# A gated layer and a state-space layer, written as one program

## The chip, the cores and the metric

The kernel runs on one core of a Trainium2 chip. Its engines are TensorE (PE), VectorE (DVE), ScalarE (ACT), GpSimd (POOL) and SyncE (SP, which here only issues DMAs). The metric is the device time of one execution in microseconds, lower is better. Three runs of the kernel before have a median of 1828.38 us (1827.24 to 1828.49).

## The reference, cut to what matters

A network of four layers on 4 x 512 tokens of 128 channels; ahead of every mixer and feed-forward part (but the first) the stream x is replaced by its norm ("post-norm"), and each part adds to x. The change concerns the gated feed-forward part of layer 0 and the state-space part of layer 1, with the norm between them:

```
gated part, per token (weights ternary, each output with its own scale):
  g = silu(x W1) * (x W2)            128 -> 512
  g = gelu(g H1); g = gelu(g H2)     512 -> 512, twice
  x = x + g W3                       512 -> 128
norm: x = (x - mean(x)) / sqrt(var(x) + 1e-5)
state-space part, per batch of 512 tokens:
  xn = norm(x) scaled; xp = xn Wp + b; u = softplus of two branches of xp (summed later)
  per branch: delta = softplus((u Wdr) Wdt + b);  B, C = u Wbc   (16 states)
  for each of the 16 states: h[t] = exp(delta A) h[t-1] + delta u B[t];  y += C[t] h[t]
  x = 2 x + (y + u D) * silu(xp)
```

## The kernel before

Everything stands transposed: channels on the 128 partitions, tokens in the free dimension, x in one tile xT of 128 x 2048. A batch is 512 columns. A program is a list of stages (STAGES); each stage opens a block in which every engine has its own written-out queue, joined by semaphores (`wait(engine, flag, count)`), and the next stage's block starts when all engines have ended this one. There is no planner: the order within an engine is the order of the code.

`gated_mlp_stage` (L886) starts with `layernorm_stage` on all four batches, during which SP fetches the weights. Then per batch: `up` (8 products, two by two, with silu on ACT and the gate's product on DVE), `first` (4 groups of 4 products, a gelu after each group), `second` (the same), and the output (4 products into the first hidden bank), which DVE adds to xT. PE's order is up(0), then first(i), up(i + 1), second and out(i). The hidden products use four PSUM banks, up another four. `first` waits for the add of the batch before (L943), since the output sits in its bank, and the output waits for all four gelus (L949). Silu and Gelu lie in two tables of ACT, which loads one when the function changes.

`ssm_stage` (L1034) again starts with `layernorm_stage` on all batches, with `wide_range`: Ln from one table and Exp from another (L137, L143). Then batch 0 is prepared (`prepare(0, s)` for the 18 steps s on PE, ACT and POOL, one chain: square, variance, root, xn, xp, two branches, softplus, rank, delta, the B and C rows in three bf16 parts, which SP's DMAs place, gate, delta and du). All its products go through one PSUM bank, `prep`. Then 64 pairs (4 batches x 16 states): per pair PE spreads B and C to all channels (`spread_b`, `spread_c`), ACT copies B (`keep_b`) and makes the decays (`decays`, dA), POOL the input (`inputs`, dbu), DVE the scan (L1427) and its product with C (hc), and PE adds it up in y. `steps(k)` spreads the preparation of batches 1 to 3 over the pairs, at most two steps a pair at the start and one after that. Step 17 makes a doubled copy of x; at a batch's end `add_gated` on POOL writes x.

Of the kernel before, what the change touches and what calls it, by code (L numbers as in the profile page):

```python
# [14 lines left out]
B = 4  # L15
# [868 lines left out]


def gated_mlp_stage(core, A, xT):  # L886
    nc = core.nc
    w_loaded = core.flag("f0_w_loaded")
    hidden_loaded = core.flag("f0_hidden_loaded")
    up_ready = core.flag("f0_up")  # L890
    silu_ready = core.flag("f0_silu")
    gated_ready = core.flag("f0_gated")
    hid1_ready = core.flag("f0_hid1")
    gelu1_ready = core.flag("f0_gelu1")
    hid2_ready = core.flag("f0_hid2")
    gelu2_ready = core.flag("f0_gelu2")
    out_ready = core.flag("f0_out")
    added = core.flag("f0_added")
    with ExitStack() as mem:
        w12 = core.sb(mem, "f0_w12", [C, 2, HID])  # L900
        wh = core.sb(mem, "f0_wh", [P, 2, HT, HID])
        w3 = core.sb(mem, "f0_w3", [P, HT, C])
        scales = core.sb(mem, "f0_scales", [P, 4 * HT + 1])

        def load_weights(sp):
            sp.dma_start(w12[:, :, :], A["f0_w12"]).then_inc(w_loaded, 16)
            sp.dma_start(scales[:, :], A["f0_scales"]).then_inc(w_loaded, 16)
            sp.dma_start(wh[:, :, :, :], A["f0_wh"]).then_inc(hidden_loaded, 16)
            sp.dma_start(w3[:, :, :], A["f0_w3"]).then_inc(hidden_loaded, 16)

        layernorm_stage(core, xT, "f0_ln", prefetch=load_weights)
        silu = core.sb(mem, "f0_silu_sb", [P, 2, N])
        gated = core.sb(mem, "f0_gated_sb", [P, HT, N])
        hid1 = core.sb(mem, "f0_hid1_sb", [P, HT, N])
        hid2 = core.sb(mem, "f0_hid2_sb", [P, HT, N])
        up_ps = [core.ps(mem, f"f0_up_ps{n}", [P, N]) for n in range(4)]
        hid_ps = [core.ps(mem, f"f0_hid_ps{n}", [P, N]) for n in range(HT)]
        block = mem.enter_context(core.block())

        def scale(n, m=0):  # L920
            return scales[:, n * HT + m:n * HT + m + 1]

        @block.tensor
        def _(pe):
            def up(i):
                for m in range(HT):

                    wait(pe, gated_ready, HT * i + max(m - 1, 0))
                    for n in range(2):
                        last = nc.tensor.matmul(up_ps[2 * (m % 2) + n][:, :], w12[:, n, m * P:(m + 1) * P],  # L930
                                                xT[:, cols(i)], start=True, stop=True)
                    last.then_inc(up_ready, 1)

            def hidden(layer, src, ready):
                for m in range(HT):
                    for k in range(HT):
                        last = nc.tensor.matmul(hid_ps[m][:, :], wh[:, layer, k, m * P:(m + 1) * P], src[:, k, :],
                                                start=(k == 0), stop=(k == HT - 1))
                    last.then_inc(ready, 1)

            def first(i):
                wait(pe, gated_ready, HT * (i + 1))
                wait(pe, added, i)  # L943
                hidden(0, gated, hid1_ready)

            def second_and_out(i):
                wait(pe, gelu1_ready, HT * (i + 1))
                hidden(1, hid1, hid2_ready)
# [49 lines left out]
        def _(dve):  # L998
# [18 lines left out]
            add(B - 1)  # L1017

BRANCHES = 2
STATES = 16
DT_RANK = 64
# [2149 lines left out]
```

## Time and profile before

| | |
|---|---|
| median of three runs | 1828.38 us |
| profiled execution | 1827.19 us, span 1825.3 us, mean granted clock 0.92 |
| busy in the span | PE 83%, DVE 57%, ACT 51%, POOL 22% |
| gated layer's products | 335.83 to 501.22 us |
| norm ahead of the state-space layer | 501.5 to 514.1 us |
| preparation of batch 0, to the first scan | 514.4 to 560.42 us |
| 64 pairs | 560.42 to 806.2 us |

The span runs from the first to the last instruction; the run's time is 1.9 us longer. A matmul of fp32 is recorded as two passes, so 16 products appear as x32. PEld is TensorE's load of weights, which runs beside PE. In an answer in order of time, neighbours of one kind are merged into one row, the bracket at its end is the idle time of the engine before it and what ended it. A granted clock of 1.00 is 2.4 GHz, 0.50 is 1.2 GHz.

### The profile page before, as it was taken

Reading aid. Unit: us, or ns where it says so; the run is one execution under the profiler, and the core shown is the slowest. Engines: PE = TensorE matmul, PEld = TensorE weight load, DVE = VectorE, ACT = ScalarE, POOL = GpSimd, SP = SyncE. Lnnn points to the kernel's source line nnn. Section 1 sums busy time; section 2 is a strip of 40 time slices with the busy share of each in tenths; the row PEclk is TensorE's granted clock in tenths of the full one; section 3 lists DMA queues with packets and bytes.
Section 4 is the critical chain, followed back from the end, with each engine's and each line's share of the span. In section 5 each row is a group of like instructions: output and inputs, shape, how many; then the busy total and the mean of one; then the engine's idle time right before and its main releaser. Section 6 shows DMA issues by size and latency. Waiting matters only on the chain. (4 is left out here: it accounts for less than half of the span.)

```text
span 1825.3 us, 21788 instructions
## 1 busy us (share of the span) xinstructions
PE 1520.8 (83%) x7296; PEld 653.7 (36%) x7296; DVE 1046.5 (57%) x2212; ACT 922.1 (51%) x1576; POOL 410.6 (22%) x370
## 2 busy tenths in 40 slices
PE   4699999899956989769899981495699997899998
PEld 1244444344312333234334430393122223344443
DVE  8577774110005999967677748553688843533332
ACT  4866666422156888541066751133277774344333
POOL 4101100000017988720022210372111200100000
PEclk7799999999967999999899995697599998999999
DMA  5112110100010000010111164003311203000000
GB/s 146 45 28 63 54 28 2 64 1 0 0 26 5 5 5 5 1 44 1 23 24 25 24 275 149 16 19 99 92 51 54 67 6 114 1 0 0 0 1 23
DMA packets 52111, 72.26 MB, mean 40 GB/s; under 512 B 11457, under 2 KB 44505, under 8 KB 50246
## 3 DMA queue, kind: packets, MB, share of 16 engines
q1 hardware_dynamic: 49958, 69.20, 12.4%
q0 software_dynamic: 2048, 1.73, 0.5%
q8 instruction: 58, 0.95, 0.2%
q14 instruction: 47, 0.39, 0.1%
HBM read 48.29 MB, written 18.12 MB: 36 GB/s over the span
## 5 line engine op out<-in xcount | busy, mean ns | idle before, releaser
L654 ACT ACTIVATE a_probs_sb<-a_t_ps 128x512 f32<-128x512 f32 x512 | 286.6, 596 | 128.6 <-PE a_t_ps L535 72.3
L745 DVE CUSTOM_DVE_ANT_0 a_biased<-a_s_ps,a_bias 128x512 f32<-128x512 f32 x256 | 166.2, 686 | 67.8 <-issue 67.7
L531 PE MATMUL a_t_ps<-a_stack 126*128 126x512 bf16 (+1 forms) x512 | 169.0, 394 | 30.1 <-DMA a_stack<-a_least_parts 11.7
L512 PE MATMUL a_s_ps<-a_stack 96*128 96x512 bf16 (+1 forms) x512 | 155.1, 410 | 39.7 <-DMA a_stack<-a_stacks 25.6
L1427 DVE TENSOR_TENSOR_SCAN s_h<-s_dA,s_dbu 128x1024 f32<-128x1024 f32 x64 | 146.6, 2291 | 52.1 <-POOL s_dbu L1392 44.3
L752 DVE TENSOR_REDUCE a_least_sb<-a_s_ps 128x2 f32<-128x1024 f32 x128 | 152.7, 1221 | 32.9 <-PE a_s_ps L512 32.7
L1392 POOL TENSOR_TENSOR s_dbu<-s_du,s_bs 128x1024 f32<-128x1024 f32 x64 | 152.4, 2394 | 28.0 <-DVE s_h L1427 27.3
L2777 ACT ACTIVATE c_hid<-c_up_ps,c_b 128x512 f32<-128x512 f32 x128 | 87.6, 687 | 128.8 <-PE c_up_ps L2694 125.5
L2901 DVE TENSOR_TENSOR c_hid<-c_hid,c_g_ps 128x2048 f32<-128x2048 f32 x32 | 73.1, 2287 | 126.9 <-PE c_g_ps L2712 126.9
L550 PE MATMUL a_o_ps<-a_probs_sb,a_vpad 128*16 128x512 f32 x1024 | 138.6, 615 | 0.2 <-ACT a_probs_sb L654 0.2
L1232 PE MATMUL s_y_ps<-s_hc,ident 128*128 128x512 f32 x256 | 120.5, 592 | 1.3 <-DVE s_hc L1434 1.3
L2694 PE MATMUL c_up_ps<-xT,c_w 128*128 128x512 f32 x256 | 117.0, 601 | 0.0
L2723 PE MATMUL c_y_ps<-c_hid,c_w 128*128 128x512 f32 x256 | 115.7, 593 | 1.3 <-DVE c_hid L2901 1.3
L1838 ACT ACTIVATE q_probs_sb<-q_s_ps,q_most_sb 128x512 f32<-128x512 f32 x128 | 86.6, 683 | 45.8 <-DVE q_most_sb L1916 45.0
L512 PEld LDWEIGHTS a_s_ps<-a_stack 96*128 96x128 bf16 (+1 forms) x512 | 37.8, 97 | 176.5 <-DVE a_least_sb L745 59.2
L1327 ACT ACTIVATE s_dA<-s_delta,s_decay 128x1022 f32<-128x1022 f32 x64 | 71.4, 1116 | 55.4 <-DVE s_h L1427 53.8
L1916 DVE TENSOR_REDUCE q_most_sb<-q_s_ps 128x2 f32<-128x1024 f32 x64 | 77.4, 1222 | 27.1 <-PE q_s_ps L1784 27.0
L535 PE MATMUL a_t_ps<-a_steps,a_slopes_diag 128*128 128x128 bf16 x768 | 85.6, 220 | 0.0
L535 PEld LDWEIGHTS a_t_ps<-a_steps,a_slopes_diag 128*128 128x128 bf16 x768 | 65.2, 98 | 54.9 <-issue 1.6
L1434 DVE TENSOR_TENSOR s_hc<-s_c_ps,s_h 128x1024 f32<-128x1024 f32 x64 | 78.4, 1225 | 7.4 <-PE s_c_ps L1220 5.4
L839 POOL CAST a_least_parts<-a_least_turned 16x128 bf16<-16x128 f32 x32 | 8.9, 279 | 322.7 <-ACT a_least_turned L648 322.7
L531 PEld LDWEIGHTS a_t_ps<-a_stack 126*128 126x128 bf16 (+1 forms) x512 | 43.8, 97 | 83.0 <-ACT a_probs_sb L654 48.7
(449 smaller groups left out, 2520.8 us busy)
## 6 DMA issues: line engine op xcount, KB each, us to landing
x_wu<-in_x_wu SPq DMA_DIRECT2D x2, 4096.0 KB, 18.6
a_stacks<-a_p SPq DMA_DIRECT2D x16, 384.0 KB, 3.1
a_stack<-a_stacks SPq DMA_DIRECT2D x32, 192.0 KB, 3.9
a_stack<-a_stacks SPq DMA_DIRECT2D x64, 96.0 KB, 2.4
a_stacks<-a_p SPq DMA_DIRECT2D x16, 256.0 KB, 2.5
q_q<-q_q SPq DMA_DIRECT2D x32, 128.0 KB, 2.3
x_wd<-in_x_wd SPq DMA_DIRECT2D x2, 2048.0 KB, 33.5
a_rope<-in_a_rope SPq DMA_DIRECT2D x2, 1024.0 KB, 5.5
```

Of the source, the lines that this page charges most:

```text
L512: made = nc.tensor.matmul(s_ps[:, 2 * (x % 2) + e, :], operand(0, k, pair, e, SCORE_ROWS)[:, t * P:(t + 1) * P], operand(1, k, pair, e, SC ...
L531: last = nc.tensor.matmul(out, operand(1, k, pair, e, TURNED_ROWS)[:, t * P:(t + 1) * P], operand(0, k, pair, e, TURNED_ROWS), start=True, ...
L535: last = nc.tensor.matmul(out[:, t * P:(t + 1) * P], slopes_diag[:, r, h, :], steps_table[:, :], start=False, stop=(r == 2))
L550: last = nc.tensor.matmul(o_ps[h * VPAD:h * VPAD + VWIDE, :], vpad[:, i % 2, t, g * GROUP + h, :], probs[:, y % PROB_RING, h % 2, :], star ...
L654: nc.scalar.activation(probs[:, y % PROB_RING, e, :], bank("turned", y, e), ACT.Exp, scale=-1.0).then_inc(probs_ready, 1)
L745: nc.vector.tensor_tensor_reduce(out=biased[:, e, :], in0=s_ps[:, 2 * (x % 2) + e, :], in1=bias[:, h, at:at + N], scale=1.0, scalar=3.0e38 ...
L752: nc.vector.tensor_reduce(least[:, k % 2, both], s_ps[:, 2 * (x % 2):2 * (x % 2) + 2, :], axis=AX.X, op=ALU.min).then_inc(least_ready, 1)
L1232: last = nc.tensor.matmul(y_ps[:, :], core.ident[:, :], hc[:, p % 2, r, :], start=False, stop=(n == STATES - 1 and r == BRANCHES - 1))
L1392: nc.gpsimd.tensor_tensor(dbu[:, p % IN_RING, :, :], du[:, i % 2, :, :], bs[:, p % B_RING, :, :], ALU.mult).then_inc(input_ready, 1)
L1427: nc.vector.tensor_tensor_scan(h[:, k % 2, :, :].rearrange("p r t -> p (r t)"), dA[:, :, :].rearrange("p r t -> p (r t)"), dbu[:, k % IN_R ...
L2694: nc.tensor.matmul(up_ps[up_use(n, m) % UP_BANKS][:, :], w1[:, e, m * P:(m + 1) * P], xT[:, cols(i)], start=True, stop=True).then_inc(up_r ...
L2723: last = nc.tensor.matmul(y_ps[:, :], w2[:, e, k, :], hid[:, n % HID_RING, k, :], start=(e == 0 and k == 0), stop=(e == E - 1 and k == CH_ ...
```

## The change

The two stages become one, `gated_and_ssm_stage`, in one block with one `layernorm_stage` ahead (the gated layer's), during which SP fetches the weights of both (4 and 8 DMAs).

The gated products keep their order, but with two hidden banks used in turn (`hid_ps`), and a bank of the output's own. Behind each group of PE comes `beside(q)`, q counting the groups of batch i (12 i + m in `first`, 12 i + 4 + m in up(i + 1), 12 i + 8 + m in `second`). It holds: the product for the bias (q 8), the norm's centre and variance of batches 0 to 2 (q 12, 14; 32, 34; 36, 38), the steps of batch 0's preparation (`SIDE`, q 22 to 39) and its first B product (q 46). The norm of batches 0 to 2 goes: centre on PE, copy to SBUF on DVE, square on ACT, variance on PE, copy on DVE, Ln and Exp on ACT with a table each, product on DVE. Batch 3's norm is put into the preparation of batch 2 (steps 6, 7, 8, 11), with squares and product on POOL and the copy on ACT. Batch 0's square moves to POOL, its gate's `below` to step 3, its doubled copy behind the first pair's decays. The Silu, Gelu, logarithm and preparation functions of ACT are written out as one list. The gated layer's tiles share memory with the scans' (gated with bs, hid1 with h, hid2 with hc), the PSUM banks with dA, b_ps, c_ps and y_ps; so DVE waits for the last gelu before it clears dA, and adds batch 3's output to xT after the first scan.

```diff
+BIAS_AT = 8
+CENTRE_AT = (12, 32, 36)
+VARIANCE_AT = (14, 34, 38)
+SIDE = {22: 1, 25: 3, 26: 4, 27: 5, 34: 9, 35: 10, 36: 11, 37: 12, 38: 13, 39: 14}
+FIRST_B_AT = 46
+LAST_CENTRE, LAST_SQUARE, LAST_ROOT, LAST_NORM = 6, 7, 8, 11
...
+            def first(i):
+                wait(pe, gated_ready, HT * (i + 1))
+                for m in range(HT):
+                    wait(pe, gelu1_ready, HT * i + m - 1 if m >= 2 else 0)
+                    for k in range(HT):
+                        last = nc.tensor.matmul(hid_ps[m % 2], wh[:, 0, k, m * P:(m + 1) * P], gated[:, k, :],
+                                                start=(k == 0), stop=(k == HT - 1))
+                    last.then_inc(hid1_ready, 1)
+                    beside(12 * i + m)
+            def second_and_out(i):
+                wait(pe, gelu1_ready, HT * (i + 1))
+                for m in range(HT):
+                    if i == B - 1 and m == 2:
+                        wait(pe, norm_kept, B - 1)
+                        wait(pe, norm_var_kept, B - 1)
+                    elif m >= 2:
+                        wait(pe, gelu2_ready, HT * i + m - 1)
...
+                wait(pe, added, i)
+                for k in range(HT):
+                    wait(pe, gelu2_ready, HT * i + k + 1)
+                    last = nc.tensor.matmul(out_ps, w3[:, k, :], hid2[:, k, :], start=(k == 0), stop=(k == HT - 1))
...
+            def norm_rstd(j, var):
...
+                nc.scalar.preload_act_table_set("natural_log")
+                nc.scalar.activation(norm_log[:, :], var, ACT.Ln, bias=core.eps[:, 0:1]).then_inc(norm_logged, 1)
+                logarithms_next()
...
+                nc.scalar.activation(norm_root[:, :], norm_log[:, :], ACT.Exp, scale=-0.5).then_inc(norm_rooted, 1)
...
+            for m in range(HT):
+                gelu1(1, m)
+                if m == 1:
+                    norm_squares(0)
+            silus(2)
+            norm_rstd(0, norm_log[:, :])
...
+            for m in range(HT):
+                gelu2(1, m)
+            logarithms_next()
+            root_again(0)
+            for m in range(HT):
+                gelu1(2, m)
+                if m == 1:
+                    project(0)
+                    gate_below(0)
+                if m >= 2:
+                    terms(0, m - 2)
+            silus(3)
+            logarithms_next()
+            exponential(0)
+            logarithm(0)
+            gate_exp(0)
+            gate_log(0)
+            for m in range(HT):
+                gelu2(2, m)
+                if m == 1:
+                    norm_squares(1)
+                if m == 2:
+                    keep_rank(0)
+            terms(0, 2)
+            norm_rstd(1, norm_log[:, :])
+            gate_sigmoid(0)
+            gelu1(3, 0)
+            terms(0, 3)
+            gelu1(3, 1)
+            norm_squares(2)
+            keep_part(0, 0)
+            gelu1(3, 2)
+            keep_part(0, 1)
+            gelu1(3, 3)
+            keep_part(0, 2)
+            norm_rstd(2, norm_log[:, :])
+            exponential(1)
+            logarithm(1)
+            for m in range(HT):
+                if m == HT - 1:
+                    keep_b(0)
+                gelu2(3, m)
+            logarithms_next()
...
             decays(0)
-            for p in range(B_RING):
+            for p in range(1, B_RING):
                 keep_b(p)
...
+            gate_up(0)
+            gate_up(1)
+            add(0)
...
+            keep_centred(0)
+            keep_variance(0)
+            gate_up(2)
...
+            normalise(0)
+            add(1)
+            gate_up(3)
+            keep_centred(1)
+            keep_variance(1)
+            add(2)
+            normalise(1)
+            keep_centred(2)
+            keep_variance(2)
+            normalise(2)
+            wait(dve, gelu2_ready, HT * B)
+            nc.vector.memset(dA[:, :, 0:1], 0.0).then_inc(firsts_zeroed, 1)
```

## Rows read from the trace of the kernel before

**Rows 1.** The page, its first line.

```profile
span 1825.3 us, 21788 instructions
```

**Rows 2.** Busy time by stretch; each engine: us (instructions), then clock, DMA.

```profile
core 0: us, PE busy (x) PEld busy (x) DVE busy (x) ACT busy (x) POOL busy (x), PEclk, DMA share, GB/s
...
386.40:426.80 40.40, 38.54 (x88) 16.52 (x89) 3.75 (x5) 10.81 (x14) 0.00 (x0) 1.00 0.00 1
...
501.30:514.40 13.10, 7.42 (x16) 2.80 (x16) 2.48 (x4) 9.89 (x14) 0.00 (x0) 0.90 0.37 88
...
514.40:560.40 46.00, 21.08 (x30) 4.67 (x30) 0.59 (x4) 22.32 (x32) 15.95 (x10) 0.50 0.02 5
...
590.00:806.50 216.50, 181.91 (x520) 69.23 (x518) 206.01 (x120) 155.31 (x178) 174.47 (x82) 1.00 0.01 3
```

**Rows 3.** Order of time, PE in one gated batch: start, us, instruction, idle before.

```profile
386.44 13.97 PE L937 MATMUL f_hid_ps<-f_gated_sb,f_wh 128*128 128x512 f32 x32 [0.94 <-DVE xT L1010]
400.24 7.43 PE L930 MATMUL f_up_ps<-xT,f_w 128*128 128x512 f32 x16
407.51 13.90 PE L937 MATMUL f_hid_ps<-f_hid_sb,f_wh 128*128 128x512 f32 x32
422.19 3.70 PE L951 MATMUL f_hid_ps<-f_hid_sb,f_w 128*128 128x512 f32 x8 [0.78 <-ACT f_hid_sb L985]
```

**Rows 4.** Order of time, ScalarE: a change of table in that batch.

```profile
401.15 1.28 ACT L971 ACT_TABLE_LOAD   x1
402.44 0.69 ACT L971 ACTIVATE f_silu_sb<-f_up_ps,f_scales 128x512 f32<-128x512 f32 x1
```

**Rows 5.** Order of time: start of batch 0 and the joint between the layers.

```profile
346.05 13.97 PE L937 MATMUL f_hid_ps<-f_gated_sb,f_wh 128*128 128x512 f32 x32 [1.66 <-DVE f_gated_sb L1004]
...
500.47 0.75 DVE L1010 SCALAR_TENSOR_TENSOR xT<-f_hid_ps,f_scales,xT 128x512 f32<-128x512 f32 x1 [33.41 <-PE f_hid_ps L951]
...
520.09 1.26 POOL L1353 TENSOR_TENSOR s_xn<-xT,s_rs 128x512 f32<-128x512 f32 x1 [218.75 <-ACT s_rs L1266]
...
560.42 2.29 DVE L1427 TENSOR_TENSOR_SCAN s_h<-s_dA,s_dbu 128x1024 f32<-128x1024 f32 x1 [44.30 <-POOL s_dbu L1392]
```

**Rows 6.** The tile s_prep: min/median/max ns of one pass.

```profile
L1179 PE MATMUL s_prep<-s_xp,s_wide x16: 590/593/1222, 524.4 to 692.8; 128*128 128x512 f32 x16
...
L1185 PE MATMUL s_prep<-s_u,s_wdr x16: 592/643/1114, 536.1 to 706.8; 128*64 128x512 f32 x16
...
L1204 PE MATMUL s_prep<-s_parts,s_minus x8: 400/400/632, 548.3 to 724.5; 64*64 64x512 bf16 x8
```

**Rows 7.** Order of time: the first pairs of scans.

```profile
562.21 1.02 ACT L1321 ACTIVATE s_bs<-s_b_ps 128x1024 f32<-128x1024 f32 x1 [1.19 <-PE s_b_ps L1212]
...
564.34 2.29 DVE L1427 TENSOR_TENSOR_SCAN s_h<-s_dA,s_dbu 128x1024 f32<-128x1024 f32 x1
...
566.12 2.04 PE L1169 MATMUL s_prep<-s_sq,avg 128*128 128x512 f32 x2 [1.72 <-ACT s_sq L1259]
...
575.98 2.29 DVE L1427 TENSOR_TENSOR_SCAN s_h<-s_dA,s_dbu 128x1024 f32<-128x1024 f32 x1 [0.91 <-ACT s_dA L1327]
```

**Rows 8.** Order of time: scans of batch 1 beside the preparation of batch 2.

```profile
644.95 2.29 DVE L1427 TENSOR_TENSOR_SCAN s_h<-s_dA,s_dbu 128x1024 f32<-128x1024 f32 x1
...
645.66 0.62 ACT L1295 ACTIVATE s_sigmoid<-s_sigmoid 128x512 f32<-128x512 f32 x1
...
647.33 1.12 ACT L1327 ACTIVATE s_dA<-s_delta,s_decay 128x1022 f32<-128x1022 f32 x1 [1.06 <-DVE s_h L1427]
...
648.58 2.29 DVE L1427 TENSOR_TENSOR_SCAN s_h<-s_dA,s_dbu 128x1024 f32<-128x1024 f32 x1
```

**Rows 9.** Groups by line: an input product on POOL; ScalarE later, Silu between copies.

```profile
L1392 POOL TENSOR_TENSOR s_dbu<-s_du,s_bs 128x1024 f32<-128x1024 f32 x64 | 152.4, 2394 | 28.0 <-DVE s_h L1427 27.3 <-ACT s_bs L1321 0.4
...
L2449 ACT ACTIVATE x_results_sb<-x_d_ps,x_weight 80x128 f32 (+1 forms) x32 | 11.5, 361 | 1.2 <-PE x_d_ps L2413 1.2
...
L2457 ACT ACT_TABLE_LOAD x1 | 1.3, 1283 | 59.6 <-PEq L2034 59.6
```

More of the change, by code:

```diff
@@ new lines, in up @@
+            def up(i):
+                for m in range(HT):
+                    wait(pe, gated_ready, HT * i + m - 1)
+                    if i == 2 and m == 0:
+                        wait(pe, norm_kept, 1)
+                        wait(pe, norm_var_kept, 1)
+                    for n in range(2):
+                        last = nc.tensor.matmul(up_ps[2 * (m % 2) + n], w12[:, n, m * P:(m + 1) * P],
+                                                xT[:, cols(i)], start=True, stop=True)
+                    last.then_inc(up_ready, 1)
+                    if i > 0:
+                        beside(12 * (i - 1) + 4 + m)
@@ L1243, in _ @@
+            wait(pe, w_loaded, 32)
+            up(0)
+            wait(pe, hidden_loaded, 32)
+            for i in range(B):
+                first(i)
+                if i + 1 < B:
+                    up(i + 1)
+                second_and_out(i)
+            for p in range(1, B_RING):
                 spread_b(p)
@@ L1296, in prepare @@
+                if s in (4, 5):
+                    terms(j, s - 4)
+                if s == 6:
+                    exponential(2 * j)
+                if s == 7:
+                    logarithm(2 * j)
+                if s == 8:
+                    gate_exp(j)
+                if s == 9:
+                    keep_rank(j)
+                if s in (10, 11):
+                    terms(j, s - 8)
                 if s == 11:
[L1297 to L1299 removed]
+                    gate_log(j)
@@ new lines, in terms, with exponential @@
+            def terms(j, n):
+                r, bias = n % 2, cst[:, 3 + n:4 + n] if n < 2 else cst[:, 5:6]
+                wait(act, v_ps_ready, 4 * j + n + 1)
+                if n % 2 == 0:
+                    wait(act, u_ready if n else delta_ready, j + 1 if n else j)
+                nc.scalar.activation(v[:, r, :], prep, ACT.Relu, bias=bias)
+                nc.scalar.activation(e[:, r, :], prep, ACT.Abs, bias=bias).then_inc(terms_ready, 1)
+            def exponential(n):
+                wait(act, terms_ready, 2 * n + 2)
+                nc.scalar.activation(e[:, :, :], e[:, :, :], ACT.Exp, scale=-1.0).then_inc(exp_ready, 1)
@@ new lines, in gate_below, with gate_sigmoid, double @@
+            def gate_below(j):
+                wait(act, gate_sum_ready, j)
+                nc.scalar.activation(below[:, :], xp[:, :], ACT.Relu, scale=-1.0).then_inc(below_ready, 1)
+            def gate_sigmoid(j):
+                wait(act, gate_sum_ready, j + 1)
+                nc.scalar.activation(sigmoid[:, :], sigmoid[:, :], ACT.Exp, scale=-1.0).then_inc(sigmoid_ready, 1)
+            def double(j):
+                wait(act, normed, j + 1)
+                wait(act, added_up, j - 1)
+                nc.scalar.activation(doubled[:, j % 2, :], xT[:, cols(j)], ACT.Copy, scale=2.0).then_inc(doubled_ready, 1)
```

423 lines of the change are left out of this document (224 added, 199 removed).

## The prediction, made before the changed kernel ran

> **What bounds the kernel now.** I read the page for the span [rows 1], then a table of stretches [rows 2], then PE's and ScalarE's order of time in one gated batch [rows 3, 4], then the joint between the two layers [rows 5]. Three regimes follow one another. In the gated layer TensorE is the bound: a batch takes 40.4 us, PE is busy 38.54 of them at granted clock 1.00 (the upper of its two levels, 2.4 GHz), while ACT is busy 10.81 and DVE 3.75 [rows 2]. Then come 59.2 us, from the last residual add of the gated layer (500.47 + 0.75) to the first scan (560.42) [rows 5], in which no engine is full: a norm of all four batches (13.1 us) and the preparation of batch 0 (46.0 us, one dependent chain over PE, ACT and POOL, with PE busy 21.08 and the granted clock at 0.50, the lower level, 1.2 GHz) [rows 2]. Then 64 scans at 3.63 us bound by DVE (206.01 of 216.5 busy) [rows 2, 8].
>
> The change moves the middle regime's work into the first. So what counts is how much PE gets longer there, whether ACT's new chains make PE stand, and what the scans give back.
>
> **The gated layer with its side work.** I start at 346.05, where the first hidden product of batch 0 starts [rows 5]; nothing ahead of it changes but eight more DMA issues on SP behind the four of the gated weights, in a norm stage that SP does not set. A 128x512 fp32 product is two passes; 16 products take 400.24 - 386.44 = 13.80 us [rows 3], so 0.863 each, a hidden group of four 3.45.
>
> Removed per batch: the last product no longer waits for all four gelus (0.78 idle ahead of 422.19) and the next batch's first product no longer waits for the residual add (0.94 idle ahead of 386.44) [rows 3], because the output has a bank of its own.
>
> Added on PE until the last hidden group: three centre, three variance, one second variance, one xp, two branch and two dt products, all 128x512 fp32: 12 x 0.863 = 10.4. The rank pair and the B/C pair write different columns and last 0.64 by median record of one pass, about 1.08 for four passes of one pair in the scans [rows 6]; I take 0.9 each without the tail, 1.8. Two bf16 corrections (0.40 with the tail [rows 6]; 0.25 taken), one B product 0.43, the bias product 0.2: in all 13.5. From below 11 (bf16 and bias hidden in loads of weights); from above 18, if each interrupted stream pays its 0.59 record in place of the 0.43 pass on both passes of 16 products.
>
> They stand behind single hidden groups: the bias in second(0); centre and variance 0 in first(1); the second variance in second(1); xp and branches in first(2); centre 1, rank, variance 1 and a dt in second(2); the other dt, centre 2, the B/C pair, variance 2 and the corrections in first(3); B in second(3). With these the phases start at: second(0) 367.1; first(1) 384.7 (20 products and the bias); second(1) 407.5; first(2) 426.1; second(2) 450.4; first(3) 471.1; second(3) 489.9; its end 504.1. The stalls that stand in this: the up phase takes 7.27 for eight products of 6.90 [rows 3], so 0.4 in up(1) and up(2), 1.0 in up(3), where the silu's table load stands behind terms(0, 1); 0.5 in second(1); 1.0 ahead of second(3), which waits for the fourth gelu as before. By totals: 164 gated products x 0.863 = 141.5, side 13.5, stalls 3.3, together 158.3, the same within 0.3.
>
> **Where ACT could be late.** ACT gains tables: 22 loads in place of 11 until the scans run, 11 x 1.28 = 14.1 us [rows 4], and the preparation's functions, some 20 us. Beside a batch's 30 us of idle ACT this fits; what counts is each place at which PE now waits for a gelu, since the hidden products have two banks in place of four.
> (a) second(1), third group: it waits for gelu2(1, 0). ahead of it stand, from the last silu's end at 408.4: load, Ln 0.69, load, Exp 0.63, the small Exp 0.22, load = 5.4, gelu 0.69: 414.6 against PE at 414.4. A stall of 0.2 and a refill of 0.3.
> (b) second(2), third group: from the silus' end at 451.2: load, Exp and Ln of 1024 columns (about 1.05 and 1.15), gate Exp 0.62 and Ln 0.7, load, gelu: 458.1 against PE at 458.2 (centre(1) comes before). No stall, no slack.
> (c) root_again(0) sits behind gelu2(1, 3) with a load: rstd at about 426.3, POOL's xn 1.26 [rows 5] later, needed on PE at 433. u (twice xn's size, some 2.4) follows the logarithm at 455, needed at about 462. rank, terms and parts each come one hidden group (3.45) before the product that reads them. The parts' six DMAs, alone in SP's queue by then, are issued from 480 to 490; the B product is at 500.
> So each new wait in PE's queue (behind which all later gated products stand) is met except (a). VectorE's new waits: keep_centred and keep_variance stand ahead of gate_up(2), but are done by 398, before silus(2) at 402; normalise(0) waits for the root behind gate_up(2) and is needed by POOL's square, which PE wants at 418 (root at 412.2, so 414.6). POOL waits for nothing anyone else queues behind. The VectorE copy out of PSUM isn't in this trace: between 0.3 (half) and 0.75, the residual add that reads PSUM [rows 5]; I take 0.7, and it has 3.45 of cover: if that is gone, the excess goes on PE one for one.
> Square, Identity, Abs, Relu and Copy run under the Gelu table here. That one set serves them beside the heavy function is shown for Copy next to Silu (32 copies between Silus, with one load at the Silus' line [rows 9]), not for Gelu. I take no load. If each excursion needed two (2.56), about ten excursions would add some 26 us to ACT, of which a hidden group hides 3.45 less the functions themselves; about 1 us would show at each.
>
> A rule of the Trainium skill (ScalarE: Activation LUTs, What ACT_TABLE_LOAD costs) says that a switch costs the load of about 1283 ns and a drain of about 1380 ns more. The trace agrees with the load alone: 401.15 + 1.28 and the next function starts at 402.44 [rows 4]. By the rule the sum would be rival 3 below.
>
> **To the first scan.** It needs no output product. After 504.1: result 0.2, gelu2(3, 3) 0.69, load 1.3, decays 1.1 [rows 8], start 0.1: 507.5. POOL's delta, z, du and first input follow the logarithm at about 496.5 in four operations (2.4 + 1.3 + 2.4 + 2.4) and end near 505, so they are covered by 2.5 us. First scan 507.5 against 560.42: **52.9 us earlier**. That contains the whole norm stage, two joints, the lower clock of the preparation and the chain itself.
>
> **What the scans give back.** Early pairs: before, three of four B copies lay ahead of the first scan (the fourth at 562.21 [rows 7]). Now PE gets to B(1) only after the output product (507.6), and ACT takes copies 1 to 3 (1.65 apart, product and copy) ahead of dA(1): scan(1) comes 6.3 after scan(0) in place of 3.9. The doubled copy (0.6) now stands there too, but batch 1's variance and the products near it run at the upper level (before: 2.04 for a pair of passes [rows 7] that two records of 0.59, 0.43 apart, make 1.02), so scan(1) to scan(3) is some 1.4 shorter. From scan(1) to scan(3) it was 11.64 [rows 7]. Net 1.0 given back (bounds: -1 to +5).
> Batch 3's norm now runs inside batch 2's preparation. Its POOL operations (1.26 each) fall in pairs where POOL has nothing else but the input product (2.4 of 3.63 [rows 8, 9]). On ACT the copy fits; but the root, at step 8, puts load, Ln, load, Exp = 3.9 behind the gate's Exp, which ended at 646.28, while dA was to start at 647.33 [rows 8]: 2.9 late once, and DVE, full, can't make it up. Bounds 0 (if cover appears) and 4.2 (all of it, with its waits).
> m_ln's POOL now clears 66 flags in place of 47; the gated layer's norm clears the attention's 47 in its 11 us without being late, so nothing is taken, 6 us if a flag takes as long as that allows.
>
> **Sum.** 52.9 - 1.0 - 2.9 = 49.0. The profiled execution took 1827.19 for a span of 1825.3; 1827.19 - 49.0 = **1778.2**. It lies 1.2 under the median of the runs, so a median near 1779 would be the same forecast. Its own range from the terms' bounds: 1773 to 1785.
>
> **Rivals.**
> 1. ACT or a side chain is late at many groups. For: (b) has no slack, and all side products stand in PE's one queue. Against: 30 idle us of ACT a batch, 3.45 of cover a group. Ten stalls of 1 us (excursions with loads, above) give 1788; should the chain not be ready at the end, so that a part of the 46 us stays, up to 1800. Chance 0.21.
> 2. It ends slower: the clock. Side products that wait for ACT and POOL leave PE idle as between 514.4 and 560.4, and the granted clock falls to the lower level in the gated layer. Each pass then costs 0.43 more, and some 360 passes lie there: from 115 passes on, a third of them, the gain is gone; half of them gives 1778 + 77 = 1855. For: 0.50 with PE busy 21 of 46 us. Against: PE never waits above 1 us here, and the gated batch held 1.00 through its 0.78 and 0.94 of idle [rows 2, 3]. The Trainium skill (TensorE: Matmul & The Clock Gate, Part 1) has the throttled state as the default which activity releases; the trace agrees with 0.50 and 1.00 in these two stretches. Chance 0.04.
> 3. A change of table costs twice its load. Then 1.4 more stands at each: up(1), up(2), up(3) one each, second(1) three, second(2) two, the exit one: nine, some 12 us, 1790. Against: the two rows at 401.15 and 402.44. Chance 0.03.
> 4. The change does not do what it says: norm and preparation stay beside nothing, because an early wait holds the gated layer until the preparation is over. Then 59 us come back in another place, no change. Nothing in the order written out makes this happen. Chance 0.02.
> The forecast has 0.70.
>
> **Numbers.** Forecast 0.70 (1773 to 1785), rival 1 0.21 (1785 to 1800), 3 at 1790. Leaving out the upper part of rival 1 and rivals 2 and 4, the range is 1772 to 1794. Of no change (0.2%, 3.7 us) only rival 4 and the edge of 2: 0.02; slower 0.04; faster 0.94.
>
> **What would show it.** PE: the phases' starts above; a batch of 41 to 45 us with the side products inside, granted clock 1.00 from 346 to 510. The last gelu starts near 504, the first scan near 507.5. ACT: 1.28 loads with the next function right behind; none ahead of a Square or Identity after a Gelu. Third group of second(1) and second(2): idle under 1 us. Scan(1) 6 us after scan(0); one gap of 3 us in batch 1's scans near the 21st pair, nowhere else. I am wrong if PE shows waits of over 2 us for a gelu or a side operand, if the first scan is not near 507, or if the scans' pitch leaves 3.63 elsewhere.

## The result

The changed kernel takes 1783.79 us (median of 8 runs, 1781.97 to 1785.02) against 1827.2 for the kernel before (8 runs, 1824.04 to 1828.49): a ratio of 0.9762 with a 95% interval of 0.9751 to 0.9773, 43 us faster. The forecast was 1778.2 with a range of 1772 to 1794, so the gain has the predicted sign and place, and is 5.6 us smaller than forecast. The profiled execution took 1783.85 us for a span of 1782.0.

Its busy time by stretch, with the columns of [rows 2] (the heading row is shown again; the seventh value is the granted clock):

```profile
core 0: us, PE busy (x) PEld busy (x) DVE busy (x) ACT busy (x) POOL busy (x), PEclk, DMA share, GB/s
386.40:427.00 40.60, 40.41 (x94) 17.55 (x93) 5.71 (x10) 17.95 (x23) 1.51 (x2) 1.00 0.00 0
...
506.00:530.00 24.00, 18.31 (x42) 6.67 (x40) 12.70 (x9) 16.18 (x20) 13.28 (x7) 0.79 0.00 0
530.00:760.00 230.00, 193.95 (x554) 73.98 (x554) 214.97 (x126) 169.50 (x195) 182.59 (x86) 1.00 0.01 3
...
518.00:524.00 6.00, 5.97 (x10) 2.55 (x11) 2.66 (x3) 2.32 (x3) 2.46 (x2) 0.59 0.00 0
```

A gated batch now fills PE (40.41 of 40.60 busy; 38.54 of 40.40 before), ACT has 17.95 in it in place of 10.81, and the 46 us at clock 0.50 are gone. What has stayed is the low clock in the first 24 us of the scans: 0.79, and 0.59 in a part of it. In the kernel before it was 0.80 there:

```profile
560.00:584.00 24.00, 19.26 (x47) 7.52 (x48) 16.25 (x9) 16.62 (x21) 15.77 (x8) 0.80 0.00 0
```

I split both programs at the same instructions: the first hidden product of batch 0, the first scan, the seventh scan, the last scan, the end.

| stretch | before | after | difference | forecast |
|---|---|---|---|---|
| start to first hidden product | 346.05 | 346.75 | +0.70 | 0 |
| to the first scan | 214.37 | 162.31 | -52.06 | -52.9 |
| scan 0 to scan 6 | 29.47 | 33.38 | +3.91 | +1.0 |
| scan 6 to scan 63 | 208.69 | 211.45 | +2.76 | +2.9 |
| last scan to the end | 1026.72 | 1028.11 | +1.39 | 0 |

The differences sum to -43.30, the spans' difference. The first row lies ahead of everything that the change touches but eight issues of weight DMAs, and it varies by kernel: in the traces below it lies between 345.65 and 347.52. The last row varies too (below).

How the waits came out in the gated layer. ScalarE at place (a), order of time (start, us, instruction, idle before):

```profile
408.19 0.69 ACT L1382 ACTIVATE f_silu_sb<-s_ps,f_scales 128x512 f32<-128x512 f32 x1 [1.03 <-PE s_ps L1198]
408.90 1.28 ACT L1371 ACT_TABLE_LOAD   x1
410.19 0.72 ACT L1372 ACTIVATE s_n_lv<-s_n_lv,eps 128x512 f32<-128x512 f32 x1
410.93 1.28 ACT L1396 ACT_TABLE_LOAD   x1
...
412.98 1.28 ACT L1393 ACT_TABLE_LOAD   x1
414.27 0.69 ACT L1393 ACTIVATE s_hc<-s_ps,f_scales 128x512 f32<-128x512 f32 x1
```

Each load of 1.28 has its function right behind it (408.90 + 1.28 = 410.18, the logarithm at 410.19). PE in the same kernel:

```profile
388.65 1.02 PE L1163 MATMUL s_ps<-xT,centre 128*128 128x512 f32 x2
...
396.38 1.02 PE L1168 MATMUL s_ps<-s_n_sq,avg 128*128 128x512 f32 x2
...
407.99 10.72 PE L1223 MATMUL s_ps<-s_h,f_wh 128*128 128x512 f32 x24
...
446.89 3.70 PE L1198 MATMUL s_ps<-xT,f_w 128*128 128x512 f32 x8 [0.71 <-DVE s_bs L1573]
...
454.72 7.17 PE L1223 MATMUL s_ps<-s_h,f_wh 128*128 128x512 f32 x16
...
491.31 10.57 PE L1223 MATMUL s_ps<-s_h,f_wh 128*128 128x512 f32 x24 [0.51 <-ACT s_h L1388]
```

The rows at 407.99 and 454.72 run through the third group of second(1) and second(2), the two places that had been called tight, with no idle shown; the 24 passes at 407.99 take 10.72 where those of second(0) took 10.55, so 0.2 at most was lost. The row at 446.89 is up(3), that at 491.31 the entry of second(3). With one of 0.19 in up(2), at 404.45, these are all the waits that the trace shows of PE from the first hidden product to the last output product: 1.41 us.

The joint, in order of time:

```profile
505.59 3.60 PE L1230 MATMUL s_ps<-s_hc,f_w 128*128 128x512 f32 x8
505.85 0.69 ACT L1393 ACTIVATE s_hc<-s_ps,f_scales 128x512 f32<-128x512 f32 x1 [2.27 <-PE s_ps L1223]
506.55 1.28 ACT L1396 ACT_TABLE_LOAD   x1
...
507.85 1.12 ACT L1407 ACTIVATE s_ps<-s_delta,s_decay 128x1022 f32<-128x1022 f32 x1
509.02 0.60 PE L1136 MATMUL s_ps<-s_bc_parts,s_select 96*128 96x512 bf16 x2
509.06 2.29 DVE L1624 TENSOR_TENSOR_SCAN s_h<-s_ps,s_dbu 128x1024 f32<-128x1024 f32 x1 [2.40 <-ACT s_ps L1407]
...
510.82 0.59 PE L1136 MATMUL s_ps<-s_bc_parts,s_select 96*128 96x512 bf16 x2 [1.21 <-ACT s_bs L1401]
...
512.62 0.96 PE L1136 MATMUL s_ps<-s_bc_parts,s_select 96*128 96x512 bf16 x2 [1.20 <-ACT s_bs L1401]
513.37 1.06 PE L1144 MATMUL s_ps<-s_bc_parts,s_select 96*128 96x512 bf16 x2
...
515.75 2.29 DVE L1624 TENSOR_TENSOR_SCAN s_h<-s_ps,s_dbu 128x1024 f32<-128x1024 f32 x1
...
518.03 2.04 PE L1087 MATMUL s_ps<-s_sq,avg 128*128 128x512 f32 x2 [2.24 <-ACT s_sq L1259]
...
522.60 2.29 DVE L1624 TENSOR_TENSOR_SCAN s_h<-s_ps,s_dbu 128x1024 f32<-128x1024 f32 x1 [0.34 <-ACT s_ps L1407]
```

Gelu, load, decays, scan: 505.59 to 509.06 is 3.47, forecast 3.4. Then PE has little to do: a B product of 0.6, 1.21 idle, another, 1.20 idle. From 512.62 on its products are slower (0.96 and 1.06 for a pair that took 0.60), and the variance at 518.03 takes 2.04 as in [rows 7], twice the 1.02 of such a pair in the gated layer. This is where the missing microseconds are first to be looked for.

### The profile page after: what moved, and what is told of

It reads as the page before. It is cut to its first block and busy times, and to the rows that moved or that the text cites. A ratio compares the mean times of both kernels' runs of the same rounds, so it can differ in the third digit from the quotient of the medians.

```text
span 1782.0 us, 21833 instructions
## 1 busy us (share of the span) xinstructions
PE 1513.7 (85%) x7296; PEld 654.0 (37%) x7296; DVE 1049.5 (59%) x2217; ACT 935.6 (52%) x1586; POOL 413.9 (23%) x373
## 5 line engine op out<-in xcount | busy, mean ns | idle before, releaser
L1624 DVE TENSOR_TENSOR_SCAN s_h<-s_ps,s_dbu 128x1024 f32<-128x1024 f32 x64 | 146.6, 2290 | 12.9 <-ACT s_ps L1407 8.9
L1157 PE MATMUL s_ps<-s_hc,ident 128*128 128x512 f32 x256 | 120.8, 594 | 1.3 <-DVE s_hc L1633 1.3
L1407 ACT ACTIVATE s_ps<-s_delta,s_decay 128x1022 f32<-128x1022 f32 x64 | 71.4, 1116 | 52.3 <-DVE s_h L1624 52.0
L1633 DVE TENSOR_TENSOR s_hc<-s_ps,s_h 128x1024 f32<-128x1024 f32 x64 | 78.4, 1225 | 10.7 <-PE s_ps L1144 8.7
```

The source lines that it names most:

```text
L1157: last = nc.tensor.matmul(y_ps, core.ident[:, :], hc[:, p % 2, r, :], start=False, stop=(n == STATES - 1 and r == BRANCHES - 1))
L1624: nc.vector.tensor_tensor_scan(h[:, k % 2, :, :].rearrange("p r t -> p (r t)"), dA.rearrange("p r t -> p (r t)"), dbu[:, k % IN_RING, :, : ...
```

## The experiments

The times of the kernels of experiments 1 to 3 and of the banks alone stand beside 1826.79 for the kernel before (13 runs); those of the kernel with useless products beside late gelus (experiment 5) and of the last one beside 1827.15 (9); the other four beside 1826.43 (7). Beside the changed kernel's 0.9762 (0.9751 to 0.9773), the intervals of experiment 1 and of the last kernel are clear of it to the faster side, those of experiment 4's two kernels to the slower side; the others overlap it, and there it is the traces, one execution each, that tell. "From the first product" is counted from batch 0's first hidden product, 162.31 to the first scan in the changed kernel.

**1. The clock in the first pairs: useless products in PE's idle.** They are extra work, written to the preparation's free bank and read by nobody.

```diff
             for p in range(1, B_RING):
                 spread_b(p)
+                if p < B_RING - 1:
+                    idle_products(1)
...
+                if k == 0:
+                    idle_products(3)
```

> The changed kernel with five products of no use (fp32, 128x512, into the bank of the preparation) where PE idles between the last output product and the variance of batch 1: one behind each of the B products of pairs 1 and 2, three ahead of the variance. Theory (the clock falls to its lower level because PE idles there, and this costs the pairs 1 to 3 some 2.5 us): granted clock 1.00 up to 530, the variance's two passes in 1.0 in place of 2.04, scans 0 to 6 in about 31 us in place of 33.4: 1781.5 us. Rival (ACT's and DVE's order sets these pairs, not PE's clock): scans 0 to 6 still 33 us or more, 1784 us or later by the products added.

1778.35 us, ratio 0.9731 (0.9715 to 0.9748). The clock of that stretch and PE in it:

```profile
506.00:530.00 24.00, 21.04 (x58) 8.42 (x58) 14.71 (x9) 17.89 (x22) 15.43 (x7) 1.00 0.00 0
```

```profile
513.80 2.74 PE L1243 MATMUL s_ps<-f_w,ident 128*128 128x512 f32 x6
516.38 1.08 PE L1087 MATMUL s_ps<-s_sq,avg 128*128 128x512 f32 x2
```

The clock is 1.00 in place of 0.79, the variance takes 1.08 in place of 2.04, and scan 0 to scan 6 takes 30.32 in place of 33.38. More work on PE made the stretch 3.06 shorter: the clock is the cause. The three first gaps became 6.32, 5.64 and 4.44; scan 1 to scan 3 is thus 10.08, where the prediction, reckoning with the upper level, had 10.24. The median fell by 5.4, 2.4 more than these 3.06. In this trace two stretches that the edit doesn't touch differ as well: the one behind the last scan was 5.3 us shorter (1022.84), and scan 6 to scan 63 was 1.2 longer (experiment 3 comes back to that).

**2. The order of the B products.** Those of pairs 1 to 3 go among the last hidden groups, their copies among the last gelus.

```diff
-                if q == FIRST_B_AT:
+                if q >= FIRST_B_AT:
                     wait(pe, select_loaded, 16)
-                    spread_b(0)
+                    spread_b(q - FIRST_B_AT)
...
-FIRST_B_AT = 46
+FIRST_B_AT = 44
```

> The changed kernel took 1783.8 us; its scans 0 to 6 take 33.4 us (29.5 before the change). Here PE makes the B products of pairs 1 to 3 behind the last hidden groups, ACT copies them among its last gelus, and PE comes to the first C product straight from the output product. Theory (the order of the B copies costs the first gap, the lower clock the ones after it): the first scan 0.9 us later (two more B products ahead of the last hidden group), the gap from scan 0 to scan 1 3.9 in place of 6.7, the next gap still 6.3 to 6.8, since PE still idles about 3 us and its products stay at the lower level: 1782 us. Rival (the gaps are set by ACT's list, whatever the order): scan 1 still 6 us or more after scan 0, 1784.5 us.

1781.75 us, ratio 0.9749 (0.9733 to 0.9766). The gaps are 3.98, 5.95 (6.3 to 6.8 expected) and 5.45: the first is 2.71 shorter, so the order of the copies sets it, and scan 0 to scan 6 takes 29.29. The clock of 506 to 530 was 0.93, the variance took 1.78 behind 4.05 us of idle. The first scan comes 163.28 from the first product, 0.97 later, since the copies stand ahead of the last gelus. To the seventh scan that leaves 3.1 us, as much as the clock gave; how far the two are the same 3 us no run here tells, as no kernel has both.

**3. The gap at the 21st pair: batch 3's logarithm from the joint table.** That table holds logarithm and exponential together and is the one loaded there already.

```diff
-                nc.scalar.preload_act_table_set("natural_log")
+                if j < B - 1:
+                    nc.scalar.preload_act_table_set("natural_log")
                 nc.scalar.activation(norm_log[:, :], var, ACT.Ln, ...)
-                logarithms_next()
+                if j < B - 1:
+                    logarithms_next()
```

> [...] Theory (the 2.77 us lost once at the 21st pair are the two loads on ACT ahead of the next decays): the gap of 6.40 us becomes about 3.9 (Ln and Exp alone are 1.3 against 1.06 of idle), no other gap changes: 1781.3 us. Rival (the pair waits for the variance or for POOL's squares): the gap stays above 5 us, 1783 us or more.

1781.28 us, ratio 0.9751 (0.9733 to 0.9769). In the changed kernel ScalarE and VectorE showed at this place:

```profile
598.84 1.28 ACT L1371 ACT_TABLE_LOAD   x1
600.14 0.69 ACT L1372 ACTIVATE s_n_lv<-s_ps,eps 128x512 f32<-128x512 f32 x1
600.84 1.28 ACT L1396 ACT_TABLE_LOAD   x1
602.14 0.63 ACT L1376 ACTIVATE s_n_rs<-s_n_lv 128x512 f32<-128x512 f32 x1
602.67 1.10 ACT L1407 ACTIVATE s_ps<-s_delta,s_decay 128x1022 f32<-128x1022 f32 x1
...
603.90 2.29 DVE L1624 TENSOR_TENSOR_SCAN s_h<-s_ps,s_dbu 128x1024 f32<-128x1024 f32 x1 [2.85 <-ACT s_ps L1407]
```

and with the joint table:

```profile
597.48 0.68 ACT L1373 ACTIVATE s_n_lv<-s_ps,eps 128x512 f32<-128x512 f32 x1
598.19 0.63 ACT L1378 ACTIVATE s_n_rs<-s_n_lv 128x512 f32<-128x512 f32 x1
598.72 1.10 ACT L1409 ACTIVATE s_ps<-s_delta,s_decay 128x1022 f32<-128x1022 f32 x1
...
599.95 2.29 DVE L1626 TENSOR_TENSOR_SCAN s_h<-s_ps,s_dbu 128x1024 f32<-128x1024 f32 x1 [0.15 <-ACT s_ps L1409]
```

The gap falls from 6.40 to 3.70, by the two loads (2.56) and little else; the other gaps behind the first pairs stay. VectorE's 2.85 of idle is the table change, all but 0.15.

That is not its whole price in every trace. Seven of the traces here have the gap of 6.40: that of the changed kernel, of experiments 1 and 2, of the second kernel of experiment 4 and of the three of experiment 5. In all seven PE idles three times in and right behind it (0.74, 0.55 and 1.0 us) and goes on with the same products. In the traces of the changed kernel and of experiment 4 these run at their old pace; in the five others they run at the lower level. The same four products, in the changed kernel and in experiment 1's, and a scan of the latter:

```profile
607.95 1.88 PE L1157 MATMUL s_ps<-s_hc,ident 128*128 128x512 f32 x4
...
604.18 3.23 PE L1157 MATMUL s_ps<-s_hc,ident 128*128 128x512 f32 x4
...
611.95 2.29 DVE L1633 TENSOR_TENSOR_SCAN s_h<-s_ps,s_dbu 128x1024 f32<-128x1024 f32 x1 [1.19 <-POOL s_dbu L1553]
```

The granted clock is 1.00 from 607.5 to 611.5 in the first and 0.57 from 603.4 to 607.4 in the second, and there the gap from scan 24 to scan 25 is 4.89 in place of 3.71. Scan 6 to scan 63 takes 211.4 in the two traces without this and 212.6 in the five with it, against 208.8 with the joint table: the two loads cost 2.7 us in some traces and 3.8 in others.

**4. Which part of the change gave the 52 us.** First the kernel before with nothing but the banks of the gated layer changed: two for the hidden products, one for the output, and the waits split.

```diff
-        hid_ps = [core.ps(mem, f"f0_hid_ps{n}", [P, N]) for n in range(HT)]
+        hid_ps = [core.ps(mem, f"f0_hid_ps{n}", [P, N]) for n in range(2)]
+        out_ps = core.ps(mem, "f0_out_ps", [P, N])
```

> The kernel before the change, with one part of the change alone: two hidden banks used in turn, a bank of its own for the output, so that the output waits for each gelu by itself and the next batch's first product doesn't wait for the residual add. Nothing is moved between layers. Theory: 2.0 us less per batch for three batches (40.4 becomes 38.4, as batch 0 of the changed kernel shows) and 0.9 at the last, 7 us in all: 1820 us. Rival (the gain of the two waits is given back by waits for the gelu that frees one of two banks): 1826 us or more.

The batches' periods are 38.24, 38.16 and 38.17 in place of 40.4, and the first scan comes 206.64 from the first product in place of 214.37: -7.7 (7 expected). The time is 1823.97, ratio 0.9978 (0.9968 to 0.9988), only 3 us less where 7 was expected. The stretch behind the last scan took 1030.97 in this trace (1026.72 before), which took back 4.2.

Then the changed kernel with its norms left between the products, and batch 0's preparation put back behind them.

```diff
-SIDE = {22: 1, 25: 3, 26: 4, 27: 5, 34: 9, 35: 10, 36: 11, 37: 12, 38: 13, 39: 14}
-FIRST_B_AT = 46
+SIDE = {}
+FIRST_B_AT = 99
...
+            for s in range(STEPS):
+                prepare(0, s)
```

> Only the finished batches' norms stay between the gated layer's products; batch 0's whole preparation comes after the last output product, and so do the first B products. The preparation after the gated layer took 46 us before, at the lower clock, with PE mostly waiting. My theory: the larger part of the 52 us comes from the preparation being laid beside products. Then the last residual add comes near 503 (the side products of the preparation, some 7 us, are gone from the gated stage), the preparation takes 40 to 46 us from there, the first scan starts at 545 (543 to 550) and the time is 1816 (1812 to 1822). Rival: it is the norms (13 us at the end, with two joints) that brought most, and a preparation of one batch alone would be quick now that its norm is long done; then the first scan comes before 530 and the time is under 1803.

1813.81 us, ratio 0.9929 (0.9909 to 0.9949); first scan at 540.95, 195.13 from the first product, a little earlier than the 543 to 550 expected. PE, behind its last output product:

```profile
498.15 1.02 PE L1087 MATMUL s_ps<-s_sq,avg 128*128 128x512 f32 x2
502.04 2.04 PE L1092 MATMUL s_ps<-s_xn,s_wxp 128*128 128x512 f32 x2 [2.87 <-POOL s_xn L1483]
...
516.62 1.97 PE L1109 MATMUL s_ps<-s_u,s_wdr 128*64 128x512 f32 x4 [6.13 <-POOL s_u L1486]
```

The chain is back, PE waits for POOL and ACT, and its products run at half rate behind the first such wait. By steps in this order, to the first scan: banks 7.7 (214.37 - 206.64), norms between the products, with one stage in place of two, 11.5 (206.64 - 195.13), preparation and the first B product between the products 32.8 (195.13 - 162.31).

**5. The slack of ScalarE.** Four useless copies of 128x512 (2.18 us) ahead of batch 2's second-layer gelus, place (b), and in a second kernel ahead of batch 3's.

```diff
             gate_exp(0)
             gate_log(0)
+            for n in range(4):
+                nc.scalar.activation(dbu[:, n // 2, n % 2, :], core.ones_row[:, :], ACT.Copy)
```

> Four useless 128x512 copies on ScalarE (some 2.4 us) ahead of batch 2's second-layer gelus: a delay of known size at the place that the forecast called without slack (b). Theory: ScalarE is late there by 2.4 us, PE's third group of second(2) waits for the gelu in place of the 0 of the changed kernel, and everything up to the first scan comes 1.7 to 2.4 us later (first scan 510.8 to 511.5; time +2 us, within what one round can tell). Rival: the bank's wait is covered by other side work in PE's queue (the centre products of batch 1 lie there), and the first scan stays within 0.5 us of 509.06.

> The same four copies on ScalarE (some 2.4 us) ahead of batch 3's second-layer gelus. In the changed kernel the last gelu of that batch waits for PE, not PE for it. Theory: the delay is taken up by ScalarE's idle there, PE's second(3) waits at most 1 us more, first scan within 1.0 us of 509.06, no change in the time that can be told. Rival: the third group of second(3) has no slack either, as it had none in second(2); then PE waits some 2 us and the first scan comes 2 us later.

Ahead of batch 3's gelus they cost PE 0.22 (its wait at 502.23), and the first scan comes 162.81 from the first product, 0.5 later: 1784.06 us, no change. Ahead of batch 2's they cost more than they last. PE, and the table of stretches (clock in the seventh value):

```profile
461.02 5.40 PE L1223 MATMUL s_ps<-s_h,f_wh 128*128 128x512 f32 x8 [1.95 <-ACT s_hc L1393]
466.35 1.08 PE L1109 MATMUL s_ps<-s_u,s_wdr 128*64 128x512 f32 x4
```

```profile
458.00:462.00 4.00, 2.05 (x6) 0.69 (x5) 0.00 (x0) 3.98 (x6) 3.82 (x4) 1.00 0.00 0
462.00:466.00 4.00, 4.00 (x7) 1.52 (x5) 0.00 (x0) 0.06 (x1) 0.33 (x1) 0.57 0.00 0
```

PE stands 1.95 us, and then eight passes take 5.40 in place of 3.60 at a clock of 0.57. The first scan comes 166.08 from the first product, 3.77 later. I had expected 1.7 to 2.4, so my theory had the wait and not what follows it. The median (1784.77 of two runs) can't tell this from no change.

The next kernel has the same copies, and two useless products on PE in the idle time:

```diff
                     elif m >= 2:
+                        if i == 2 and m == 2:
+                            wait(pe, terms_ready, 2)
+                            for _ in range(2):
+                                nc.tensor.matmul(prep, core.ident[:, :], w12[:, 0, :], start=True, stop=True)
                         wait(pe, gelu2_ready, HT * i + m - 1)
```

> The kernel with four useless copies on ScalarE ahead of batch 2's second-layer gelus, and now two useless 128x512 products on PE (some 1.7 us, into the preparation's free bank) just where PE waits for the late gelu. Without them PE waited 1.95 us and its next eight passes took 5.40 us in place of 3.60, at a granted clock of 0.57 from 462 to 466; the first scan came 166.08 after the first hidden product of batch 0, in place of 162.31. Theory: the second half of that loss is the clock, which falls because PE stands idle; with products in the idle time the eight passes take 3.6 again and the first scan comes 164.2 to 164.6 after the first hidden product. Rival: the slow passes have another cause that the late gelu brings (the bank or the weights being late pass by pass); then they stay above 5 us and the distance stays at 166.

```profile
458.41 1.88 PE L1224 MATMUL s_ps<-f_w,ident 128*128 128x512 f32 x4
460.52 3.70 PE L1227 MATMUL s_ps<-s_h,f_wh 128*128 128x512 f32 x8 [0.23 <-ACT s_hc L1397]
```

1784.25 us of two runs, ratio 0.9763 (0.9741 to 0.9784), which can't be told from 1784.77 either. In the trace the eight passes take 3.70 again, and the first scan comes 164.39 from the first product. The late gelu is as late as it was; 1.69 of its price of 3.77 was the clock.

**6. A version that beats both.** The early B products of experiment 2; batch 1's square, variance and root done before the scans; batch 3's logarithm directly behind the decays of its pair, its exponential behind the copy of B.

```diff
-FIRST_STEPS = ((0, 1), (2, 3), (4, 5), (6, 7))
+FIRST_STEPS = ((2, 3), (4, 5), (6,), (7,))
...
                 if k + 1 < PAIRS:
                     decays(k + 1)
+                if k == ROOT_PAIR:
+                    last_log()
                 if k + B_RING < PAIRS:
                     keep_b(k + B_RING)
+                if k == ROOT_PAIR:
+                    last_root()
```

> Three things together. The B products of pairs 1 to 3 stand among the last hidden groups and their copies among the last gelus (as in the earlier experiment, which gave 1781.75); batch 1's square, variance and root are done before the scans; batch 3's logarithm and its table loads stand directly behind the decays in one pair, ahead of the copy of B, and its exponential behind that copy. Theory: with the variance gone from the first pairs PE has no two passes at the lower clock there, first scan at 510.8 (the variance and the root in the last batch cost 1 to 1.5), scan 0 to scan 6 in 25 to 27 us in place of 33.38, the gap of 6.40 near pair 21 becomes 4.4; together 6 to 8 us less than the changed kernel: 1776 (1773 to 1779). Rival: the first pairs are held by B and C products and by ScalarE's copies, not by the variance and its clock: then scan 0 to scan 6 stays above 28 and the time above 1779.

1780.36 us, ratio 0.9749 (0.9732 to 0.9767): above the range. Scan 0 to scan 6 takes 24.53, better than expected. But the first scan came 165.38 from the first product (the copy of B and batch 1's root now stand ahead of the last gelus, and PE waits 1.06 for the third one), and the gap at pair 21 became three, of 6.35, 4.57 and 4.35. The two loads now stand between the decays and the copy of B and aren't hidden there: PE idles 2.91 us, the granted clock is 0.83 from 595 to 605, and the B and C products come late as well.

> The last kernel of the series before (B products of pairs 1 to 3 early, batch 1's square, variance and root before the scans) with the logarithms of batch 2's and batch 3's norm taken from the table that holds logarithm and exponential together, so that ScalarE loads one table less before the last gelus and two less in batch 1's scans. Theory: both things that this kernel's forerunner lost are table loads on ScalarE. The 1.06 that PE waited at 505.06 for the third gelu of the last batch goes (first scan 510.8 to 511.3 in place of 512.08), the gaps of 6.35, 4.57 and 4.35 around pairs 22 to 25 return to 3.63 to 3.75 (4.3 less), and the time is 1775 (1773 to 1777.5). Rival: the three gaps come from the order of the copy of B and the exponential in that pair (the B and C products share PE's queue), not from the loads; then two of them stay above 4.2 and the time is above 1777.5.

1775.34 us (1772.23 to 1776.94), ratio 0.9711 (0.9695 to 0.9728), 52 us under the kernel before and some 8 under the changed one. Its clock in the first pairs:

```profile
506.00:530.00 24.00, 19.94 (x56) 8.23 (x55) 15.30 (x11) 17.75 (x22) 15.87 (x8) 1.00 0.00 1
```

The time is as expected, the steps only in part, so that the time came out is partly luck: the two steps named were to give 5.4 us, and the way to the first scan gave nothing and scan 6 to scan 63 gave 2.7. The gap of 6.35 went to 3.63, so that was the loads; 4.26 and 4.35 remained, so these were not. The rival's order of the products is what is left: experiment 3 has the joint table with the old order, and 3.64 and 3.71 there. No kernel takes back the new order alone, and this one's time lies under the rival's 1777.5. And PE's 1.06 stayed too:

```profile
500.09 1.02 ACT L1411 ACTIVATE s_bs<-s_ps 128x1024 f32<-128x1024 f32 x1 [1.58 <-PE s_ps L1137]
...
502.38 1.28 ACT L1394 ACT_TABLE_LOAD   x1
503.67 1.84 ACT L1394 ACTIVATE s_hc<-s_ps,f_scales 128x512 f32<-128x512 f32 x3
```

ScalarE, rid of one load, waits 1.58 for the B product at 500.09 ahead of the same gelus. The load that I took out had been in the shadow of that product.

## Why the prediction was right, and where it was not

The profiled executions differ by 43.34 (1827.19 and 1783.85), forecast 49.0: 5.66 missing. By the table of the result: early pairs 2.91, last stretch 1.39, the way to the first scan 0.84, start 0.70, pair 21 -0.14, outside the span -0.04.

**The mis-sized term is the early pairs: +1.0 forecast, +3.91 measured.** The step reads that batch 1's variance and the products near it "run at the upper level". The first gap was right (6.3 forecast, 6.69); scan 1 to scan 3 was to shrink from 11.64 to 10.24 and grew to 12.78. PE came from a full gated layer at 1.00, but PE's idle of 1.2 us between B products, twice, and 2.24 ahead of the variance let the clock fall. With products in that idle time it took 10.08 (experiment 1): the arithmetic was right, its condition was not. The bounds of the term (-1 to +5) held it, and with it the forecast, not the reasoning. I had asked of the clock whether it would fall in the gated layer, where PE is full, and not of the place right behind, where PE stands between the B products as it did before the change (clock 0.80 then, 0.79 now).

**The first scan.** 52.06 earlier against 52.9. The side products take 14.3 by the starts of what follows them, forecast 13.5 (whose terms add up to 13.3); the waits come to 1.41, forecast 3.3; what is left of the 158.8 us up to the output product, the 164 gated products, is 143.2, forecast 141.5. These are three misses, of +0.8, -1.9 and +1.7, and that their sum is small is luck: the rank and B/C pairs and the two dt products took 1.0 each where I had 0.86 to 0.9, and second(1) lost 0.2 at most where I had 0.5. The gelu of (a) ended at 414.96 (forecast 414.6), that of (b) at 458.14 (458.1), from a first product that came 0.70 later than in the forecast. ScalarE loads 20 tables up to the first scan, where I had counted 22. VectorE's copy out of PSUM took 0.69 (0.7 taken).

**No slack at (b)** was right to the point: 2.18 us more on ScalarE and PE stood 1.95. What such a stall costs I had as the stall; it was nearly twice that (3.77), again by the clock.

**Pair 21** was right in the mechanism named, as experiment 3 shows: 2.9 forecast, 2.76 measured, one gap of 6.40 where 3.63 to 3.64 stood. That the size fits so well is in part luck: the trace of the changed kernel is one of the two in which the clock held behind this gap, and in five others 1.2 more was lost, which the forecast didn't have.

**The rivals.** 1 (ScalarE late at many groups): 1.41 us of waits in all; no load stands between the gelu at 457.45 and the one at 467.48, though a Square (459.00) and a Copy (462.94) ran in between. 2 (the clock falls in the gated layer): the clock held 1.00 from 346 to 506. The mechanism is real none the less: it acted in the first pairs, in five traces behind pair 21, and in the gated layer when a wait of 1.95 was put there. 3 (a change of table at twice its load): the row at 410.19 begins 1.29 after its load began, and taking two loads out gave 2.70. The drain that the Trainium skill adds (ScalarE: Activation LUTs, What ACT_TABLE_LOAD costs) shows at none of these places; the measurement decides. 4: the norms and the preparation do run between the products.

**What stays open.** The stretch behind the last scan, some 1027 us of the same code, took between 1022.8 (experiment 1) and 1031.0 (the banks alone) in these traces. The traces show where a part of this lies, each time beside another granted clock. With the banks alone, 4.4 us were lost in the first steps behind the last scan (36.5 us at clock 0.77, where the kernel before took 32.1 at 0.89). In experiment 1's trace, 4.3 us were won against the changed kernel's between the same two reductions of VectorE (1252.7 to 1275.6 at clock 0.87, against 1258.2 to 1285.4 at 0.59). In the changed kernel a part of its 1.39 lies in the first 16 us behind the last scan, where the granted clock was 0.89, against 1.00 before. No run here varies that stretch by itself, so that the clock is the cause there is argued and not shown, and what sets it stays open. The 4.2 us that the banks' kernel lost there fit its 3 us in the median, where 7.7 had been gained up to the first scan.

## What to carry to other kernels

A long dependent chain over several engines is best laid between the products of a stage that fills one of them: its side products cost their own time (14.3 us with those of the norms), and the 46 us that it took by itself are gone; of the 52 us, 32.8 came from that. Then ask what TensorE's clock does right behind the full stage: here products with idle between them cost up to twice (2.04 for 1.02), and one stall of 1.95 us cost 3.77. And put table changes where nothing full waits for the engine: two loads in the scans were 2.7 us or more, while the load taken out ahead of the last gelus had cost nothing, since ScalarE waited there for a product anyway.

## What the runs showed of the hardware that I had not expected

A single idle of 1.95 us on TensorE, in the middle of a stage at granted clock 1.00, was followed by eight passes in 5.40 us in place of 3.60 (0.57 from 462 to 466), and by 1.00 again from 466 on. Waits of 0.51 and 0.71 in the changed kernel were followed by no slower pass. And the same idle need not have the same effect twice: three idles of 0.74, 0.55 and 1.0 us within 7 us at pair 21 were followed by 4 us at a granted clock of 0.57 or 0.58 in five traces, and at 1.00 in two. Useless products in the idle time shortened both stretches where they were tried: by 3.06 us in the first pairs, where the program became faster by it, and by 1.69 in the gated layer (166.08 to 164.39), which its median doesn't show.
